# Routed 3x3 convolution and spectral convolution on one core: the cosine operand mixed in single precision, the residual taken from the weights

## The chip, the cores and the metric

The kernel runs on one core of a Trainium2 chip. The metric is the device time of one execution in microseconds (us). The engines are named as the profile names them: PE (TensorE matmuls), PEld (its weight loads), DVE (VectorE), ACT (ScalarE), POOL (GpSimd) and SP (SyncE, which issues all DMAs here).

## The reference, cut to what matters

There are 16 images of 16 channels and 512 x 512 pixels, in fp32. Layer 1 below is the part that the change touches.

```python
# layer 0: x = x + conv3x3(gn(x), kernels mixed from 3 experts by softmax routing) + bias
x = x + _L0_conv_ref(_gn(x), w_experts, bias, fc_w, fc_b)
# layer 1: group norm, 2-D real FFT, a 3x3 convolution over the frequencies (complex weights),
# inverse FFT, and the residual
X  = rfftn(_gn(x), axes=(-2, -1))
Yr = conv(Xr, wr) - conv(Xi, wi) + b_real
Yi = conv(Xr, wi) + conv(Xi, wr) + b_imag
x  = x + irfftn(Yr + i*Yi, axes=(-2, -1))
```

A 3x3 convolution in frequency is, in the image domain, a product with cosines and sines of the pixel's position, so that no FFT is computed: along a row the input stands once plain, once times the cosine and once times the sine, and each of the three is mixed over the 16 channels with weights that depend on the row. The frequencies that a real FFT leaves out bring in a Hilbert transform along the row.

## The kernel before, in words

An image is cut into 64 strips of 8 rows (`D`, `NS`). A strip is one tile of 128 partitions (16 channels x 8 rows) by 512 columns. The loops run over 4 strips at a time (`UN`), `u` is the strip within them, and `v = u % 2` picks one of two buffers. All engines run their own program and meet at semaphores.

**Before the images** the 64 weight blocks of layer 1 are built once (`weights_turn`, `strip_weights`, ACT at L587 and L588, POOL at L337 and L339) and stored to `wj_scratch` in DRAM. Each has 64 plain fp32 columns, and for the cosine and the sine a high and a low fp16 half.

**Each image** goes through four stages.

- `route`: group statistics, softmax over the experts, the mixed 3x3 kernels `wc` and `wh`. Short, serial, between DVE, ACT and PE. The last two strips of the image before are finished inside it (`unfold`).
- Layer 0, `conv_turn`: PE convolves a strip (L440 to L452), ACT and DVE fold its halves together into `x1`, which holds the whole image, and DVE accumulates sums for the next norm.
- The head of layer 1: norm factors, edge terms and bias terms (L462 to L516 on PE, L908 to L1024 on DVE). POOL adds `bterm` to strip 0 of `x1` at L376.
- Layer 1, `mix_turn`, 64 strips. This is the part around the change.

A strip of the mix goes around the engines in this way. ACT normalises `x1` into `xn` (L635, L636). DVE multiplies it by the cosine (`cos_product`, L985, L986) and by the sine (`sin_product`, L990, L991) into `xf`. ACT rounds both to fp16 (`products_high`, L642, L644), DVE subtracts to get the low halves (`products_low`, L996, L998) and releases `x_ready`. PE then does `columns`: for each of 4 parts of the strip, 4 fp32 matmuls (L529; the profile shows an fp32 matmul as two instructions) and 24 fp16 matmuls (L536: cosine and sine, three products of halves each). The 4 matmuls of a round work on 4 row groups of 32 partitions. After it, PE does `rows_back` for the strip before: 4 transposes (L548), 4 fp32 matmuls with `hm` (L553), one fp16 matmul (L556), and releases `y_done`. ACT copies the product from `tps` to `tcols` (L684) and brings the finished strip from PSUM to `yp` (`keep_output`, L671, L673). DVE adds the residual (`unfold`, L808) and unfolds the strip into the output tile (L812, L813), which SP stores (L292). The orders within an engine are fixed:

```python
PE : columns(k), rows_back(k - 1)
ACT: tcols(k), normalise(k + 2), keep_output(k - 1), products_high(k + 2)
DVE: unfold(k - 2), products_low(k + 1), stats(k), cos_product(k + 2), sin_product(k + 2)
SP : load weights(i), store(i - 4), load x of the next image
```

`stats` (L786) is the first pass over the next image; the last image has none. `columns(k)` waits for `x_ready`, for its weights in `wring` (a ring of 4, loaded at L303), and for `t_copied` of the strip before, since `tps` is single. `normalise` waits for `t_done` of the strip whose buffer it writes over.

Of the kernel before, what the change touches and what calls it, by code (L numbers as in the profile page):

```python
# [55 lines left out]
ehalo_zeroed halo_done g1_nps g1_norm bias_added bterm_mm g1_fh g1_fl g1_fm waits_passed consts_loaded orders_built dall_packed bases_built wj_built  # L56
left_edges edges_ready conv_done half_ready fold_done acc_zeroed rows_summed rows_kept sel4_built accc_done accs_done sq_done s_done sj_kept
stats_read x0f_ready xcf_ready xsf_ready xch_ready xsh_ready x_ready t_done t_copied y_done
# [8 lines left out]
def emit(nc, x, e_main, e_halo, bias, fcw, fcb, d_all, gf_raw, em, frow, trig, hmat, hmat16, modt, gavg, ghalo, ident, sel,  # L67
# [3 lines left out]
    with ExitStack() as ctx:  # L71
# [40 lines left out]
        x16 = xparts[:].bitcast(F16).rearrange("k v t (h a b c) -> k v t h a b c", h=2, a=2, b=2)  # L112
        xn = xparts[:, :, 0].rearrange("k v (a b c) -> k v a b c", a=2, b=2)
        wring = sb("wring", [P, UN, WJ])
        whalf = wring[:].bitcast(F16)
        wplain = wring[:, :, 0:NW]
        w16 = whalf[:, :, 2 * NW:6 * NW].rearrange("k v (t h a n) -> k v t h a n", t=2, h=2, a=2)
        wmix = whalf[:, :, 2 * NW:6 * NW].rearrange("k v (t h n) -> k v t h n", t=2, h=2)
# [31 lines left out]
        sel4 = sb("sel4", [P, NF])  # L150
        onesm = sb("onesm", [P, P])
# [18 lines left out]
        def col(i, n=P):  # L170
            return sm[0:n, i:i + 1]
# [156 lines left out]
        def _(pool):  # L328
# [4 lines left out]
            with pool.Fori(0, IT) as it:  # L333
                for u in range(UN):
# [4 lines left out]
                    nc.gpsimd.tensor_tensor(w16[:, v, :, 1], wf[:, v].rearrange("k (a t) n -> k t a n", a=2)[:, 1:3],  # L339
                                            w16[:, v, :, 0], ALU.subtract).then_inc(s["wj_built"], 1)  # L340

            def image(b):
# [41 lines left out]
        def _(pe):  # L384
# [14 lines left out]
            def image(b):  # L399
# [118 lines left out]
                def columns(k, u, count):  # L518
# [3 lines left out]
                    pe.wait_ge(w_loaded[u], count)  # L522
                    pe.wait_ge(s["t_copied"], k + 1)
                    for sg in range(2):
                        for p in range(2):
                            for q in range(4):
                                rows = slice(32 * q, 32 * q + 32)
                                o = W * q + 4 * C * (2 * sg + p)
                                nc.tensor.matmul(tps[:, o:o + 4 * C], xn[rows, v, sg, p], wplain[rows, u],  # L529
                                                 start=True, stop=False)  # L530
                            for t in range(2):
                                for n, (hs, hmv) in enumerate(PAIRS):
                                    for q in range(4):
                                        rows = slice(32 * q, 32 * q + 32)
                                        o = W * q + 4 * C * (2 * sg + p)
# [23 lines left out]
                def mix_turn(it):  # L559
                    for u in range(UN):  # L560
                        k = b * NS + it * UN + u
                        columns(k, u, (b * IT + it + 1) * 16)
# [9 lines left out]
        def _(act):  # L572
# [8 lines left out]
            with act.Fori(0, IT) as it:  # L581
                for u in range(UN):
# [4 lines left out]
                    nc.scalar.activation(wplain[:, u % 2].rearrange("k (a n) -> k a n", a=2), wkinds[:, 0], ACT.Copy)  # L587
                    nc.scalar.activation(w16[:, u % 2, :, 0], wkinds[:, 1:3], ACT.Copy).then_inc(s["wh_ready"], 1)  # L588

            def image(b):  # L590
# [85 lines left out]
                def mix_turn(it):  # L676
                    last = isinstance(it, int) and it == IT - 1
                    for u in range(UN):
# [12 lines left out]
                        if not (last and u >= UN - 2):  # L691
                            products_high(k + 2, v)
# [470 lines left out]
```

## Time and profile before

| | |
|---|---|
| three runs | 9277.84, 9285.00, 9285.94 us; median 9285.0 |
| profiled execution | 9292.59 us, of which the span of instructions is 9290.8 us |
| granted TensorE clock, mean over the span | 0.969 |
| busy share of the span: PE, PEld | 86%, 53% |
| DVE, ACT, POOL | 88%, 60%, 6% |
| DMA | 1160.66 MB, 125 GB/s |

The busy shares are means over stages that have different limits, so they don't say which engine sets the time of a stage. A matmul's end is modelled, and PE's busy time counts overlapping matmuls once. The starts of matmuls and loads are the surer reading, and the prediction goes by differences of starts.

### The profile page before, as it was taken

The page shows a single profiled execution, that of the slowest core. Times are in us where ns is not written, and L with a number is a line of the kernel's source. Part 1 is how long each engine was busy: PE and PEld are TensorE (multiplying, and loading weights), DVE is VectorE, ACT ScalarE, POOL GpSimd, SP SyncE. Part 2 cuts the span into 40 slices and gives each one's busy share as a digit, 9 for nine tenths or more (in the row PEclk, how much of TensorE's full clock was granted, in tenths as well). Part 3 has the DMA queues.
Part 4 walks back from the last instruction along what each step waited for, and adds up shares of the span by engine and source line. Part 5 has one row for each costly group of instructions (what it writes and reads, how often), then busy time and mean ns, then how long its engine had stood idle before and what let it go on. Part 6 is the DMA issues. An engine that isn't in the chain of part 4 may idle for free.

```text
span 9290.8 us, 433191 instructions
## 1 busy us (share of the span) xinstructions
PE 8014.3 (86%) x159170; PEld 4956.6 (53%) x159170; DVE 8163.3 (88%) x25345; ACT 5550.4 (60%) x13698; POOL 572.0 (6%) x2725
## 2 busy tenths in 40 slices
PE   1989889898898988989889798897989889898898
PEld 0374554736547365473645637456374564736547
DVE  6898988989889898898988989888898888988889
ACT  1484664846648475583755737557484664846648
POOL 2100001010000100001000010000100001010000
PEclk9999999999999999999999999999999999999999
DMA  5454444544445444454444544445454454544533
GB/s 152 114 137 129 117 132 112 141 128 117 132 112 143 126 117 130 111 141 126 119 130 112 140 122 124 131 115 135 116 134 129 115 134 111 142 127 115 135 101 94
DMA packets 743466, 1160.66 MB, mean 125 GB/s; under 512 B 108632, under 2 KB 250856, under 8 KB 742968
## 3 DMA queue, kind: packets, MB, share of 16 engines
q1 hardware_dynamic: 743096, 1155.29, 47.3%
q8 instruction: 286, 4.69, 0.2%
q14 instruction: 84, 0.69, 0.0%
HBM read 878.03 MB, written 276.82 MB: 124 GB/s over the span
## 4 chain that ended last, share of the span: by engine, by line
PE 42%; DVE 37%; issue 12%; DMA 3%; DVEq 2%; SPq 2%; ACT 1%; POOL 1%; ACTq 0%; POOLq 0%
PE tps L448 10%; PE tps L440 9%; PE tps L452 8%; DVE xparts L996 7%; DVE yp L808 6%; PE tps L445 5%; DVE xparts L998 5%; DVE acc L986 4%; DVE acc L991 3%; DVE acc L990 3%; PE pj L429 3%; DVE bst L786 2%; DVE acc L985 2%; DVE halo L813 1%; PE tps L529 1%
## 5 line engine op out<-in xcount | busy, mean ns | idle before, releaser
L529 PE MATMUL tps<-wring,xparts 32*128 32x64 f32 x32768 | 1901.6, 295 | 838.2 <-DVE xparts L998 835.6
L529 PEld LDWEIGHTS tps<-wring,xparts 32*128 32x128 f32 x32768 | 1539.4, 188 | 1231.6 <-DVE xparts L998 895.8
L613 ACT ACTIVATE yp<-tps 128x256 f32<-128x256 f32 x1024 | 649.1, 634 | 1850.9 <-PE tps L452 1745.3
L536 PE MATMUL tps<-wring,xparts 32*128 32x64 f16 x98304 | 1694.0, 190 | 34.2 <-issue 33.7
L536 PEld LDWEIGHTS tps<-wring,xparts 32*128 32x128 f16 x98304 | 1647.9, 104 | 38.2 <-issue 38.0
L448 PE MATMUL tps<-xs,wc 128*128 128x512 f32 x2048 | 1125.1, 631 | 0.0
L684 ACT ACTIVATE tcols<-tps 128x1024 f32<-128x1024 f32 x1024 | 1033.8, 1010 | 97.0 <-PE tps L536 94.6
L642 ACT ACTIVATE xparts<-acc 128x512 f16<-128x512 f32 x1024 | 645.5, 630 | 717.8 <-DVE acc L986 717.8
L452 PE MATMUL tps<-xs,wc 128*128 128x512 f32 x2048 | 1044.6, 591 | 0.0
L440 PE MATMUL tps<-xs,wc 128*128 128x512 f32 x2048 | 984.0, 603 | 67.4 <-POOL halo L361 67.0
L900 DVE SCALAR_TENSOR_TENSOR junk<-x,tr 128x128 bf16<-128x128 f32 x4096 | 945.2, 286 | 0.0
L890 DVE SCALAR_TENSOR_TENSOR acc<-x,mod,acc 128x512 f32<-128x512 f32 x1024 | 769.8, 752 | 136.4
L884 DVE SCALAR_TENSOR_TENSOR x<-tps,sm,yp 128x256 f32 x1024 | 493.3, 482 | 429.2 <-ACT yp L613 303.8
L602 ACT ACTIVATE junk<-x,sm 128x256 bf16 x1024 | 491.4, 480 | 486.5 <-DVE x L886 486.5
L893 DVE SCALAR_TENSOR_TENSOR acc<-x,mod,acc 128x512 f32<-128x512 f32 x1024 | 763.7, 746 | 0.0
L448 PEld LDWEIGHTS tps<-xs,wc 128*128 128x128 f32 x2048 | 327.3, 188 | 762.9 <-issue 762.9
L808 DVE TENSOR_TENSOR yp<-yp,x 128x512 f32<-128x512 f32 x1024 | 700.4, 684 | 22.1 <-ACT yp L673 21.7
L996 DVE TENSOR_TENSOR xparts<-acc,xparts 128x512 f16<-128x512 f32 x1024 | 700.9, 684 | 2.5 <-ACT xparts L642 2.5
L786 DVE BATCH_NORM_STATS2 bst<-xs 128x512 f32 (+1 forms) x1024 | 702.8, 686 | 0.2 <-DMA xs<-in_x 0.2
L998 DVE TENSOR_TENSOR xparts<-acc,xparts 128x512 f16<-128x512 f32 x1024 | 700.6, 684 | 0.0
L440 PEld LDWEIGHTS tps<-xs,wc 128*128 128x128 f32 x2048 | 375.9, 190 | 591.0 <-issue 513.3
L452 PEld LDWEIGHTS tps<-xs,wc 128*128 128x128 f32 x2048 | 386.5, 189 | 492.5 <-issue 492.5
(209 smaller groups left out, 13882.9 us busy)
## 6 DMA issues: line engine op xcount, KB each, us to landing
xs<-in_x SPq DMA_DIRECT2D x2048, 256.0 KB, 4.2
out<-halo SPq DMA_DIRECT2D x1024, 256.0 KB
halo<-in_x SPq DMA_DIRECT2D x3072, 64.0 KB, 2.2
wring<-wj_scratch SPq DMA_DIRECT2D x1024, 128.0 KB, 4.1
wj_scratch<-wring SPq DMA_DIRECT2D x64, 128.0 KB, 2.4
x<-in_d_all SPq DMA_DIRECT2D x1, 1152.0 KB
x<-in_e_main SPq DMA_DIRECT2D x1, 576.0 KB
x<-in_e_halo SPq DMA_DIRECT2D x12, 24.0 KB
```

What stands on the lines that cost most here:

```text
L440: nc.tensor.matmul(cps[u], wc[:, 0], xs[:, u // 2, u % 2, 0:W], start=True, stop=False)
L448: one = nc.tensor.matmul(cps[w], wc[:, 1], xs[:, w // 2, w % 2, 1:1 + W], start=False, stop=False)
L452: nc.tensor.matmul(cps[w], wc[:, 2], xs[:, w // 2, w % 2, 2:2 + W], start=False, stop=True).then_inc(s["conv_done"], 1)
L529: nc.tensor.matmul(tps[:, o:o + 4 * C], xn[rows, v, sg, p], wplain[rows, u], start=True, stop=False)
L536: last = nc.tensor.matmul(tps[:, o:o + 4 * C], x16[rows, v, 1 + t, hs, sg, p], wmix[rows, u, t, hmv], start=False, stop=(t, n) == (1, 2))
L684: nc.scalar.activation(tcols[:, v].rearrange("k m (q n) -> k q m n", q=4), tps[:].rearrange("k (q m n) -> k q m n", q=4, n=2 * C)[:, :, 0: ...
L786: nc.vector.bn_stats(bst[:, i], xs[:, v, w, 1:1 + W]).then_inc(s["stats_read"], 1)
L808: tt(yp[:, v], yp[:, v], x1[:, i], ALU.add).then_inc(s["yr_ready"], 1)
L890: stt(acc[:, 1], xf, mod[:, 0, bass.ds(i, 1)], acc[:, 1], ALU.mult, ALU.add).then_inc(s["accc_done"], 1)
L900: last = stt(junk2[:, 2 * t + p], x1[:, i, 1, p], 1.0, tr[:, t, p], ALU.mult, ALU.mult, accum_out=sjt[:, 2 * t + p, u:u + 1])
L996: tt(x16[:, v, 1, 1], xf[:, 1], x16[:, v, 1, 0], ALU.subtract)
L998: tt(x16[:, v, 2, 1], xf[:, 2], x16[:, v, 2, 0], ALU.subtract).then_inc(s["x_ready"], 1)
```

## The change

- The cosine product stays fp32. DVE writes it straight into `xparts` (`xw[:, v, 1]`), with no high and low halves: one ACT conversion and one DVE subtraction per strip are gone. The cosine's weights are stored in fp32 beside the plain ones.
- In `columns` each of the 4 parts now has 8 fp32 matmuls (plain and cosine, next to each other) and 12 fp16 matmuls (sine), where it had 4 and 24.
- The residual addition of `unfold` (L808) is gone, but for strip 0, where `bterm` is added in its place; POOL's addition at L376 is gone. The residual now comes out of the plain fp32 product: `back`, an identity over the channels scaled by the standard deviation (one new DVE instruction in the head), is added by POOL to the first 32 columns of each strip's plain weights after they are loaded. `columns` waits for this (`w_ready`) in place of the load.
- The mean that the norm takes away is given back in `bj` (L1005 becomes an addition of `MU1`).
- The sine product now goes ahead of the cosine product in DVE's order.
- The build of the weights: ACT makes 128 fp32 and 64 fp16 columns instead of 64 and 128, POOL subtracts 64 columns instead of 128.

```diff
-        w16 = whalf[:, :, 2 * NW:6 * NW].rearrange("k v (t h a n) -> k v t h a n", t=2, h=2, a=2)
+        wfull = wring[:, :, 0:2 * NW].rearrange("k v (t a n) -> k v t a n", t=2, a=2)
+        w16 = whalf[:, :, 4 * NW:6 * NW].rearrange("k v (h a n) -> k v h a n", h=2, a=2)
...
-                pool.wait_ge(s["x0f_ready"], b * NS + 1)
-                nc.gpsimd.tensor_tensor(x1[:, 0], x1[:, 0], bterm[:], ALU.add).then_inc(s["bias_added"], 1)
-                pool.wait_ge(s["bias_added"], b + 1)
+                pool.wait_ge(s["r_ready"], b + 1)
                 settle(pool)
+                with pool.Fori(0, IT) as it:
+                    for u in range(UN):
+                        pool.wait_ge(w_loaded[u], (b * IT + it + 1) * 16)
+                        settle(pool)
+                        nc.gpsimd.tensor_tensor(wfull[:, u, 0, 0], wfull[:, u, 0, 0], back[:], ALU.add).then_inc(
+                            s["w_ready"], 1)
...
-                    pe.wait_ge(w_loaded[u], count)
+                    pe.wait_ge(s["w_ready"], k + 1)
                     pe.wait_ge(s["t_copied"], k + 1)
                     for sg in range(2):
                         for p in range(2):
-                            for q in range(4):
-                                nc.tensor.matmul(tps[:, o:o + 4 * C], xn[rows, v, sg, p], wplain[rows, u],
-                                                 start=True, stop=False)
                             for t in range(2):
-                                for n, (hs, hmv) in enumerate(PAIRS):
-                                    for q in range(4):
-                                        last = nc.tensor.matmul(tps[:, o:o + 4 * C], x16[rows, v, 1 + t, hs, sg, p],
-                                                                wmix[rows, u, t, hmv], start=False,
-                                                                stop=(t, n) == (1, 2))
+                                for q in range(4):
+                                    last = nc.tensor.matmul(tps[:, W * q + o:W * q + o + 4 * C], xw[rows, v, t, sg, p],
+                                                            wplain[rows, u, t], start=t == 0, stop=False)
+                            for n, (hs, hmv) in enumerate(PAIRS):
+                                for q in range(4):
+                                    last = nc.tensor.matmul(tps[:, W * q + o:W * q + o + 4 * C], x16[rows, v, hs, sg, p],
+                                                            wmix[rows, u, hmv], start=False, stop=n == 2)
...
-                tt(yp[:, v], yp[:, v], x1[:, i], ALU.add).then_inc(s["yr_ready"], 1)
-                dve.wait_ge(s["yr_ready"], k + 1)
+                if isinstance(i, int) and i == 0:
+                    tt(yp[:, v], yp[:, v], bterm[:], ALU.add).then_inc(s["yr_ready"], 1)
+                    dve.wait_ge(s["yr_ready"], b + 1)
...
+                ts(back[:], same[:], col(SD1), SW, ALU.mult, ALU.mult).then_inc(s["r_ready"], 1)
...
-                def products_low(k, v):
-                    dve.wait_ge(s["xcf_ready"], k + 1)
-                    dve.wait_ge(s["xch_ready"], k + 1)
-                    tt(x16[:, v, 1, 1], xf[:, 1], x16[:, v, 1, 0], ALU.subtract)
+                def cos_product(k, v):
+                    tt(xw[:, v, 1, 0], xn[:, v, 1], tr[:, 0], ALU.mult)
+                    tt(xw[:, v, 1, 1], xn[:, v, 0], tr[:, 0], ALU.mult)
+
+                def sines_low(k, v):
+                    dve.wait_ge(s["xsf_ready"], k + 1)
                     dve.wait_ge(s["xsh_ready"], k + 1)
-                    tt(x16[:, v, 2, 1], xf[:, 2], x16[:, v, 2, 0], ALU.subtract).then_inc(s["x_ready"], 1)
+                    tt(x16[:, v, 1], xf[:, 2], x16[:, v, 0], ALU.subtract).then_inc(s["x_ready"], 1)
...
-                nc.vector.tensor_copy(q[:, 0, 0], pj[:, 0:NS]).then_inc(s["g1_jt"], 1)
+                ts(q[:, 0, 0], pj[:, 0:NS], col(MU1), None, ALU.add).then_inc(s["g1_jt"], 1)
```

## Rows read from the trace of the kernel before

**Rows 1.** Busy time by stretch: length, then each engine's busy us, PEclk, DMA share.

```profile
776.00:1005.00 229.00, 225.65 (x779) 76.29 (x780) 196.50 (x839) 92.46 (x321) 29.00 (x155) 1.00 0.47 124
...
1047.07:1318.44 271.37, 218.28 (x8320) 192.22 (x8320) 265.36 (x591) 224.11 (x472) 0.00 (x0) 1.00 0.54 142
9024.66:9277.79 253.13, 225.46 (x8603) 198.85 (x8602) 242.91 (x547) 235.93 (x488) 0.00 (x0) 1.00 0.39 94
```

**Rows 2.** Who waited for whom in 1060 to 1310 us: total us, times, longest.

```profile
PE tps L529 <- DVE xparts L998: 49.0, 54, 1.0
```

**Rows 3.** Timeline of DVE over one strip of the mix: start us, length us.

```profile
1099.38 0.68 DVE L808 TENSOR_TENSOR yp<-yp,x 128x512 f32<-128x512 f32 x1
...
1100.10 0.43 DVE L812 TENSOR_TENSOR halo<-yp 128x256 f32<-128x256 f32 x1
...
1100.78 0.69 DVE L996 TENSOR_TENSOR xparts<-acc,xparts 128x512 f16<-128x512 f32 x1
...
1101.38 0.69 DVE L998 TENSOR_TENSOR xparts<-acc,xparts 128x512 f16<-128x512 f32 x1
...
1103.92 0.69 DVE L808 TENSOR_TENSOR yp<-yp,x 128x512 f32<-128x512 f32 x1
```

**Rows 4.** Timeline of PE over the same strip, clock at 1.00.

```profile
1102.31 0.45 PE L529 MATMUL tps<-wring,xparts 32*128 32x64 f32 x8 [1.03 <-DVE xparts L998]
1102.57 0.36 PE L536 MATMUL tps<-wring,xparts 32*128 32x64 f16 x24
1102.75 0.48 PE L529 MATMUL tps<-wring,xparts 32*128 32x64 f32 x8
1103.00 0.36 PE L536 MATMUL tps<-wring,xparts 32*128 32x64 f16 x20
...
1104.72 1.06 PE L553 MATMUL pj<-hm,tcols 128*128 128x128 f32 x8
1105.61 0.38 PE L556 MATMUL pj<-f,wring 128*128 128x512 f16 x1
```

**Rows 5.** Timeline of PE at a strip that it begins without a wait.

```profile
5610.18 0.38 PE L556 MATMUL pj<-f,wring 128*128 128x512 f16 x1
5610.49 0.45 PE L529 MATMUL tps<-wring,xparts 32*128 32x64 f32 x8
```

**Rows 6.** The page's groups of the two kinds of `columns`: busy us, mean ns.

```profile
L529 PE MATMUL tps<-wring,xparts 32*128 32x64 f32 x32768 | 1901.6, 295 | 838.2 <-DVE xparts L998 835.6
...
L536 PE MATMUL tps<-wring,xparts 32*128 32x64 f16 x98304 | 1694.0, 190 | 34.2 <-issue 33.7
```

**Rows 7.** Timeline of PE at the first three strips of image 1 (clock 0.50).

```profile
1027.09 0.70 PE L529 MATMUL tps<-wring,xparts 32*128 32x64 f32 x8
1027.57 0.54 PE L536 MATMUL tps<-wring,xparts 32*128 32x64 f16 x24
1027.91 0.68 PE L529 MATMUL tps<-wring,xparts 32*128 32x64 f32 x8
...
1031.92 0.70 PE L529 MATMUL tps<-wring,xparts 32*128 32x64 f32 x8 [1.41 <-DVE xparts L998]
...
1038.45 0.48 PE L529 MATMUL tps<-wring,xparts 32*128 32x64 f32 x8
```

**Rows 8.** Timeline of ACT: the copy of `tps` after that strip.

```profile
1104.57 1.01 ACT L684 ACTIVATE tcols<-tps 128x1024 f32<-128x1024 f32 x1
```

**Rows 9.** Timeline of SP: the load of a strip's weights.

```profile
1103.13 0.34 SPq L303 DMA_DIRECT2D wring<-wj_scratch  x1
```

**Rows 10.** The page's DMA issues: count, KB each, us to landing.

```profile
wring<-wj_scratch SPq DMA_DIRECT2D x1024, 128.0 KB, 4.1
```

**Rows 11.** POOL's groups of instructions: busy us, mean ns.

```profile
L339 POOL TENSOR_TENSOR wring<-x,wring 128x128 f16<-128x128 f32 x64 | 27.7, 434 | 0.6
...
L376 POOL TENSOR_TENSOR x<-x,bterm 128x512 f32<-128x512 f32 x16 | 20.3, 1266 | 321.0 <-ACT xparts L636 321.0
```

**Rows 12.** The chain that ended last, between two images.

```profile
1331.32 4.54 DMA out<-halo
```

More of the change, by code:

```diff
@@ L55 @@
 SEMS = """
-ehalo_zeroed halo_done g1_nps g1_norm bias_added bterm_mm g1_fh g1_fl g1_fm waits_passed consts_loaded orders_built dall_packed bases_built wj_built
+ehalo_zeroed halo_done g1_nps g1_norm bterm_mm g1_fh g1_fl g1_fm waits_passed consts_loaded orders_built dall_packed bases_built wj_built
 left_edges edges_ready conv_done half_ready fold_done acc_zeroed rows_summed rows_kept sel4_built accc_done accs_done sq_done s_done sj_kept
-stats_read x0f_ready xcf_ready xsf_ready xch_ready xsh_ready x_ready t_done t_copied y_done
+stats_read x0f_ready xsf_ready xsh_ready x_ready t_done t_copied w_ready r_ready y_done
 yp_ready yr_ready y_out_ready wf_ready wh_ready
@@ L150, in emit @@
         sel4 = sb("sel4", [P, NF])
+        same = sb("same", [P, 2 * C])
+        back = sb("back", [P, 2 * C])
         onesm = sb("onesm", [P, P])
@@ L516, in image, with columns @@
                 settle(pe)
-                def columns(k, u, count):
+                def columns(k, u):
                     v = u % 2
                     pe.wait_ge(s["x_ready"], k + 2)
-                    pe.wait_ge(w_loaded[u], count)
+                    pe.wait_ge(s["w_ready"], k + 1)
                     pe.wait_ge(s["t_copied"], k + 1)
@@ L561, in mix_turn @@
                         k = b * NS + it * UN + u
-                        columns(k, u, (b * IT + it + 1) * 16)
+                        columns(k, u)
                         if not (isinstance(it, int) and it == 0 and u == 0):
@@ L833, in route @@
                 if finish:
-                    unfold(n * NS - NS - 2, NS - 2, 0, (n * (NS // 2) - NS // 2) * 16)
-                    unfold(n * NS - NS - 1, NS - 1, 1, (n * (NS // 2) - NS // 2) * 16)
+                    unfold(b - 1, n * NS - NS - 2, NS - 2, 0, (n * (NS // 2) - NS // 2) * 16)
+                    unfold(b - 1, n * NS - NS - 1, NS - 1, 1, (n * (NS // 2) - NS // 2) * 16)
                 dve.wait_ge(s["g0_sd"], n)
@@ L1015, in image @@
                 ts(sm[:, JFE:JFE + 2], sm[:, JFE:JFE + 2], -2.0 * SF / W, None, ALU.mult).then_inc(s["g1_jf"], 1)
-                products_low(b * NS, 0)
+                sines_low(b * NS, 0)
+                sin_product(b * NS + 1, 1)
                 cos_product(b * NS + 1, 1)
-                sin_product(b * NS + 1, 1)
                 dve.wait_ge(s["g1_fl"], n)
@@ L1024, in image @@
                 stt(f16[:], flow, fsel[:, 1:2], fhigh, ALU.mult, ALU.add).then_inc(s["f_ready"], 1)
-                dve.wait_ge(s["bias_added"], b + 1)
                 def mix_turn(it):
@@ L1034, in mix_turn @@
                         if not (first and u < 2):
-                            unfold(k - 2, i - 2, v, (b * (NS // 2) + it * 2 + (u - 2) // 2 + 1) * 16)
+                            unfold(b, k - 2, i - 2, v, (b * (NS // 2) + it * 2 + (u - 2) // 2 + 1) * 16)
                         if not (last and u == UN - 1):
-                            products_low(k + 1, 1 - v)
+                            sines_low(k + 1, 1 - v)
                         if more:
@@ L1046, in image @@
                 else:
-                    unfold(b * NS + NS - 2, NS - 2, 0, ((b + 1) * (NS // 2)) * 16)
-                    unfold(b * NS + NS - 1, NS - 1, 1, ((b + 1) * (NS // 2)) * 16)
+                    unfold(b, b * NS + NS - 2, NS - 2, 0, ((b + 1) * (NS // 2)) * 16)
+                    unfold(b, b * NS + NS - 1, NS - 1, 1, ((b + 1) * (NS // 2)) * 16)
             route(0, False)
```

53 lines of the change are left out of this document (25 added, 28 removed).

## The prediction, made before the kernel was run

> **What bounds the kernel now.** I read the busy time by stretch first, with the cuts laid at PE's first matmul of a strip. In layer 0 PE is busy for 225.65 of 229.00 us [rows 1]; the change leaves that stage alone. The stretch from strip 4 to strip 63 of an image's mix holds 8320 PE instructions, which is 59 strips of 141, in 271.37 us: 4.60 us per strip, of which DVE is busy 265.36/59 = 4.50 and PE 3.70. The same stage of the last image, from strip 2 to strip 63 (8603/141 = 61 strips), takes 253.13/61 = 4.15 us per strip. There DVE has no `stats` to do.
>
> The view of waits says whose turn it is: in all 54 strips of the stretch PE waits for `products_low` [rows 2]. The timeline of DVE shows it back to back: `unfold` begins at 1099.38 and again at 1103.92, and what lies between is its own work [rows 3]. So DVE sets the mix of 15 images, and the question is how far the strip can shrink before another engine holds it.
>
> PE's own length of a strip is read from starts. From the first fp32 matmul of `columns` at 1102.31 to the last matmul of `rows_back` at 1105.61 it is 3.30 us [rows 4]; where the next strip is already there PE begins it 0.31 us after that matmul [rows 5]. That makes 3.61 us, against a pitch of 4.60: PE has 1.0 us to spare in each strip.
>
> The last image's 4.15 us is neither PE's length nor quite DVE's (4.60 less 0.60 for `stats`, 4.0). It is a round trip over two strips: `columns(k)`, copy and `normalise` on ACT, the products, `unfold`, `products_low`, `columns(k + 2)`. Two strips are 8.30 us, and I take that as the measured length of this round.
>
> **The change, part by part, per strip.**
>
> DVE loses L808, which holds it from 1099.38 to 1100.10, 0.72 us, and one of two subtractions, 1100.78 to 1101.38, 0.60 us [rows 3]. Its strip falls from 4.60 to 3.28 us. ACT loses one conversion of about 0.6 us from a load that was not the bound. These two pay nothing beyond the point at which PE takes over.
>
> PE gains work. In a part of `columns` the fp16 rounds begin at 1102.57 and the next fp32 round at 1102.75: six rounds in 0.18 us, 0.03 each. The fp32 round begins at 1102.75 and the first fp16 one at 1103.00: 0.25 us for one round of four fp32 matmuls (0.26 in the first part) [rows 4]. The change takes three fp16 rounds away, 0.09 us, and puts a second fp32 round right behind the first. No row shows two of them adjacent. From above it costs 0.26, as when it is embedded among fp16 rounds. From below I take L553: eight fp32 instructions in a row, 1104.72 to 1105.61, 0.111 us each [rows 4]; a fp32 matmul is two instructions, so a round whose loads follow each other at that pace costs 0.22. Cheaper than that could only be if the loads ran behind other work altogether; nothing in a row speaks for it. I take 0.22, since fp32 behind fp32 is what L553 shows, and the change of kind is already paid by the first round. Four parts: 4 x (0.22 - 0.09) = 0.52 us; with 0.26 it would be 0.68. PE's strip becomes 3.61 + 0.52 = **4.13 us**, or 4.29.
>
> In starts an fp32 round costs 8 times an fp16 one at the same 64 moving columns, so I put its price on the loads. The Trainium skill, "TensorE: Matmul & The Clock Gate", section "LDWEIGHTS (loading the stationary operand)", says a load takes its column count divided by 1.2 GHz, whatever the rows; the trace's 0.111 agrees within 4%. For 128 columns that is 107 ns, so two per matmul would make the second round 0.214, PE's strip 4.11 and, over 976 strips, the forecast some 25 us lower.
>
> Is anything now longer than 4.13? DVE at 3.28: no. The two-strip round loses L808 and one subtraction and gains 0.52 in `columns`: 8.30 - 0.72 - 0.60 + 0.52 = 7.50, 3.75 per strip: no. The sine now goes first, so that ACT's conversion runs beside the cosine product. The copy of `tps` must end before the next `columns`: it takes 1.01 us and began 0.27 us after `columns` (1104.30) [rows 8], while PE is in `rows_back` from 1104.2 for 1.7 us: hidden with 0.3 us left, and if ACT came later than that it would lengthen each strip one to one. New is POOL's addition between the weights' landing and `columns`. For its price I use POOL's own rows: 512 fp32 columns 1.27 us, 128 mixed ones 0.43 [rows 11], a slope of 2.2 ns per column, thus some 0.22 us for 32 columns, 0.4 with the semaphores (bounds 0.15 and 0.43). SP issued the load 1.8 us after its `y_done` [rows 9], the landing takes 4.1 [rows 10], so weights plus addition are ready 1.8 + 0.3 + 4.1 + 0.4 = 6.6 us after the `y_done` that frees the slot. `columns` needs them two strips and a start later, 2 x 4.13 + 0.3 = 8.6. Covered, with 2 us left. If the cover went, half of the excess would lie on each strip. Behind POOL's addition nothing is queued but the next image's clearing of `acc`, which waits for that image's end anyway.
>
> **Per image.** Before, strips 2 to 63 took 271.37 plus 8.62 from strip 2 (1038.45) to strip 4 (1047.07) [rows 1, 7], 279.99 us. After, 61 x 4.13 = 251.9. Gain 28.1. Against it stand:
>
> - The first two strips run at a granted clock of 0.50. There an fp32 round takes 0.48 us (1027.09 to 1027.57) and the six fp16 rounds 0.34 (1027.57 to 1027.91) [rows 7], so a strip costs 4 x (0.47 - 0.17) = 1.2 us more. Strip 1 waited until 1031.92 for its operand, which hides 0.4 of the first; `rows_back` then falls partly beyond 1038.4, where the clock is full again, and gets 1 us back. I take -1.0 (bounds 0 and -2).
> - `columns` of strip 63 itself: -0.5.
> - Two `unfold` without L808 inside `route`, ahead of the store (4.54 us) on which the next image's halo loads wait [rows 12]: 2 x 0.72 = +1.4.
> - `back` in the head's serial chain: -0.1. POOL's addition at L376 goes, worth nothing: `bias_added` had long been there.
>
> That is 28.1 - 1.0 - 0.5 + 1.4 - 0.1 = 27.9 us, in 15 images 418. In the last image the mix was at 4.15 already: 253.13 - 251.9 = 1.2, less 1.5, plus 0.7 at the end: about 0. The build of the weights is a serial chain in which L339 (0.43) shrinks by 64 columns x 2.2 ns = 0.14; two buffers take turns, so 64 x 0.14 / 2 = 4 us.
>
> Sum: 9292.6 (the profiled execution; its span is 9290.8) - 418 - 4 = 8871. The profiled execution lay 7.6 us above the median of the runs, so the forecast for the median is 9285.0 - 422 = **8863 us**.
>
> With 0.26 for the adjacent round: 976 x 0.16 = 156 us more, 9019. With the start-up loss at its other bound 15 us either way.
>
> **The rivals.**
>
> A. *PE's strip is 4.13, but the copy of `tps` comes out from under `rows_back`.* `columns(k + 1)` can't start before it. Its cover is the thinnest in the sum, 0.3 us. If ACT's remaining conversion, some 0.6 us long, falls just ahead of the copy in each strip, the copy ends 0.6 later and 0.3 of it lies open: 976 x 0.3 = 293, 9156 us; half of it if it falls so in half of the strips. Against it: ACT has 1.0 us more room in a strip than its work takes, and the conversion waits for the sine, which is early in the strip. Chance 0.13 (the weights behind POOL, with 2 us of cover, are counted in).
>
> B. *An fp32 round behind an fp32 round doesn't overlap with it; slower.* By the page's groups PE is busy 1901.6 us with 4096 fp32 rounds (8 instructions each), 0.464 per round, and 1694.0 us with 24576 fp16 rounds, 0.069 [rows 6]. If that busy time is what each costs, PE's strip is 3.61 + 4 x (0.464 - 3 x 0.069) = 4.64 us. That is 15 x 61 x 0.04 = 37 us more than now and 61 x 0.49 = 30 in the last image: about 9285 + 67 - 4 = 9348 us. It decides where the second round passes 0.34 by starts, since PE's strip is then over 4.60. Against it: L553 shows fp32 behind fp32 at 0.22 for two instructions [rows 4]. Chance 0.05.
>
> C. *PE is the bound, but cheaper.* Fewer instructions, 125 per strip for 141, and a second fp32 load that starts while the first round still streams: 0.19 per round would make 4.01: 8746 us. Chance 0.08.
>
> D. *It moves nothing*, because the freed DVE time only turns into waits of the same length. Against it: PE has 1.0 us per strip to give. Chance 0.02.
>
> The forecast itself, PE as the bound with a round between 0.21 and 0.27, has 0.72; its own range is 8825 to 9030. The range for 8 in 10 reaches toward A: 8820 to 9090. A measurement of this kernel can tell about 0.2%, 19 us. Faster by more than that: the forecast, A and C, 0.93; within it 0.02; slower 0.05.
>
> **What the profile after would show.** PE should be back to back in the mix, with 4.13 us from strip to strip in all 16 images alike, no wait for L998's successor, and the wait moved to DVE and ACT; 0.47 us from the first fp32 round of a part to its first fp16 round, where it was 0.25; the mix stretch of image 1 some 28 us shorter, layer 0 at its 229 us. If the interval is 0.5 and more, the round is dearer than L553's loads; if PE still waits at the start of `columns`, the one that came last (ACT's copy, or POOL) is what I have priced wrongly at nothing.

## The result, and the profile after

Four runs of the changed kernel took 8796.80, 8800.85, 8823.99 and 8830.86 us, median 8812.4; the kernel before, in the same rounds, 9285.5. The ratio is 0.9487, 95% interval 0.9471 to 0.9504: faster by 473 us, where the forecast had 422. The profiled execution is the fastest of the four, 15.6 us under their median, while the one of before lay 7.6 above its own; so 23 us of any difference between the two traces are scatter.

The page of the kernel after: busy time by engine, the chain that ended last, and the groups that answer to [rows 6] and [rows 11] (busy us, mean ns, idle before).

```profile
PE 8380.3 (95%) x142786; PEld 5405.2 (61%) x142786; DVE 6972.1 (79%) x23330; ACT 5056.7 (57%) x12674; POOL 867.8 (10%) x3733
...
PE 89%; DMA 3%; SPq 2%; issue 2%; DVE 2%; POOL 1%; ACT 0%; DVEq 0%; POOLq 0%; ACTq 0%
...
L538 PE MATMUL tps<-wring,xparts 32*128 32x64 f32 x65536 | 2486.4, 283 | 26.9 <-ACT tcols L688 19.4
...
L385 POOL TENSOR_TENSOR wring<-wring,back 128x32 f32<-128x32 f32 x1024 | 320.6, 315 | 4350.0 <-DMA wring<-wj_scratch 4073.0
```

PE idled 838 us ahead of the first fp32 matmuls [rows 6], now 27. The chain runs through PE for 89% of the span. Lines have moved: fp32 matmuls of `columns` L529 to L538, fp16 L536 to L543, `rows_back` L548, L553, L556 to L554, L559, L562, the copy of `tps` L684 to L688.

Busy time by stretch, answering to [rows 1]: strips 2 to 9 and 9 to 61 of image 1, then strips 2 to 63 of the last image. The columns are length, PE, PEld, DVE, ACT, POOL, granted clock, DMA share.

```profile
1007.90:1038.89 30.99, 30.30 (x877) 27.27 (x876) 23.43 (x55) 22.94 (x49) 1.96 (x7) 0.94 0.51 136
1038.89:1250.47 211.58, 211.58 (x6501) 192.41 (x6501) 174.83 (x416) 173.14 (x365) 17.15 (x51) 1.00 0.61 161
...
8534.32:8782.54 248.22, 248.22 (x7626) 225.72 (x7625) 164.75 (x426) 202.20 (x425) 15.05 (x60) 1.00 0.38 96
```

PE is busy in every one of 211.58 us over 52 strips: **4.069 us per strip**, where it was 4.60. The last image has the same pitch, 248.22/61 = 4.069, from 4.15. The forecast had 4.13 for both.

PE's timeline over one strip, answering to [rows 4, 5].

```profile
1099.92 0.67 PE L538 MATMUL tps<-wring,xparts 32*128 32x64 f32 x16
1100.42 0.27 PE L543 MATMUL tps<-wring,xparts 32*128 32x64 f16 x12
1100.50 0.65 PE L538 MATMUL tps<-wring,xparts 32*128 32x64 f32 x16
...
1101.62 0.65 PE L538 MATMUL tps<-wring,xparts 32*128 32x64 f32 x16
1102.10 0.27 PE L543 MATMUL tps<-wring,xparts 32*128 32x64 f16 x12
1102.30 0.66 PE L554 MATMUL pj<-idm,tcols 128*128 128x128 f32 x4
...
1103.68 0.38 PE L562 MATMUL pj<-f,wring 128*128 128x512 f16 x1
1103.99 0.67 PE L538 MATMUL tps<-wring,xparts 32*128 32x64 f32 x16
```

From the first fp32 round of a part to its first fp16 round are 0.48 us (forecast 0.47), `rows_back` and the step to the next strip are as before (1.386 and 0.309), and PE waits for nothing. `columns`, from its first matmul to the first transpose, is 2.374 us (the median; 958 of 1008 strips lie within 1 ns of it), against 1.926 before: **+0.448, where the sum had +0.52**.

Who waits for whom in 1060 to 1300 us, answering to [rows 2]: total, times, longest.

```profile
POOL wring L385 <- DMA wring<-wj_scratch: 183.0, 49, 4.1
DVE acc L993 <- ACT xparts L642: 34.6, 49, 0.7
ACT tcols L688 <- PE tps L543: 29.0, 50, 1.5
...
ACT xparts L648 <- DVE acc L994: 8.7, 49, 0.2
```

In none of these strips does PE wait for DVE or ACT. Now the others wait, in a line that begins at PE: ACT for the end of `columns`, DVE for `normalise` on ACT, and ACT again, 0.2 us, for the sine product.

### The profile page after: what moved, and what is told of

Read it like the earlier page. It is cut to its first block, busy times and chain, and to the rows that moved or that the text cites. A ratio compares the mean times of both kernels' runs of the same rounds, so it can differ in the third digit from the quotient of the medians.

```text
span 8795.0 us, 398344 instructions
## 1 busy us (share of the span) xinstructions
PE 8380.3 (95%) x142786; PEld 5405.2 (61%) x142786; DVE 6972.1 (79%) x23330; ACT 5056.7 (57%) x12674; POOL 867.8 (10%) x3733
## 4 chain that ended last, share of the span: by engine, by line
PE 89%; DMA 3%; SPq 2%; issue 2%; DVE 2%; POOL 1%; ACT 0%; DVEq 0%; POOLq 0%; ACTq 0%
PE tps L538 24%; PE tps L456 10%; PE tps L448 10%; PE tps L460 8%; PE tps L453 5%; PE pbf L559 5%; PE pj L559 5%; PE tps L543 4%; PE pbf L554 4%; PE pj L554 3%; PE pj L437 3%; DMA xs<-in_x 1%; SPq L287 1%; PE pbf L562 1%; PE pj L562 1%
## 5 line engine op out<-in xcount | busy, mean ns | idle before, releaser
L538 PE MATMUL tps<-wring,xparts 32*128 32x64 f32 x65536 | 2486.4, 283 | 26.9 <-ACT tcols L688 19.4
L538 PEld LDWEIGHTS tps<-wring,xparts 32*128 32x128 f32 x65536 | 2276.3, 191 | 353.7 <-issue 348.5
L688 ACT ACTIVATE tcols<-tps 128x1024 f32<-128x1024 f32 x1024 | 1049.4, 1025 | 673.7 <-PE tps L543 673.7
L543 PE MATMUL tps<-wring,xparts 32*128 32x64 f16 x49152 | 1111.8, 190 | 0.0
L993 DVE TENSOR_TENSOR acc<-xparts,tr 128x256 f32<-128x256 f32 x1024 | 435.5, 425 | 814.6 <-ACT xparts L642 813.2
L543 PEld LDWEIGHTS tps<-wring,xparts 32*128 32x128 f16 x49152 | 1069.1, 113 | 0.0
L385 POOL TENSOR_TENSOR wring<-wring,back 128x32 f32<-128x32 f32 x1024 | 320.6, 315 | 4350.0 <-DMA wring<-wj_scratch 4073.0
L1003 DVE TENSOR_TENSOR xparts<-acc,xparts 128x512 f16<-128x512 f32 x1024 | 695.4, 679 | 2.5 <-ACT xparts L648 2.5
```

The costliest lines, as they stand in the source:

```text
L538: last = nc.tensor.matmul(tps[:, W * q + o:W * q + o + 4 * C], xw[rows, v, t, sg, p], wplain[rows, u, t], start=t == 0, stop=False)
L543: last = nc.tensor.matmul(tps[:, W * q + o:W * q + o + 4 * C], x16[rows, v, hs, sg, p], wmix[rows, u, hmv], start=False, stop=n == 2)
L688: nc.scalar.activation(tcols[:, v].rearrange("k m (q n) -> k q m n", q=4), tps[:].rearrange("k (q m n) -> k q m n", q=4, n=2 * C)[:, :, 0: ...
L1003: tt(x16[:, v, 1], xf[:, 2], x16[:, v, 0], ALU.subtract).then_inc(s["x_ready"], 1)
```

## The experiments

**1 and 2. The residual alone, the cosine alone.** In the first the cosine keeps its fp16 halves (`columns` as in the kernel before), only the residual moves into the weights. In the second the cosine is fp32, and `unfold` adds the residual again. The cuts below, and all that follow, are against the kernel after.

```diff
 # residual alone: columns and the products as before
-                                    last = nc.tensor.matmul(..., xw[rows, v, t, sg, p], wplain[rows, u, t], ...)
+                                nc.tensor.matmul(tps[:, o:o + 4 * C], xn[rows, v, sg, p], wplain[rows, u], ...)
+                    tt(x16[:, v, 1, 1], xf[:, 1], x16[:, v, 1, 0], ALU.subtract)
 # cosine alone: the residual as before
+                tt(yp[:, v], yp[:, v], x1[:, i], ALU.add).then_inc(s["yr_ready"], 1)
-                        nc.gpsimd.tensor_tensor(wfull[:, u, 0, 0], wfull[:, u, 0, 0], back[:], ALU.add)
```

> Only the residual half of the change: no residual addition in unfold, POOL adds the scaled identity to the plain weights, the cosine stays in two fp16 halves. Theory 1 (a strip of the mix is the longest of PE's strip, DVE's strip and half of the two-strip round): PE 3.61, DVE 4.60 - 0.72 = 3.88, round (8.30 - 0.72)/2 = 3.79, so 3.9 us per strip against 4.07 of the changed kernel; 976 x 0.18 = 175 us under it, some 8620 us, ratio to before 0.93. Theory 2 (both halves of the change earn their part of the gain, the fp32 cosine too): the residual half alone stays above the changed kernel, 8900 to 9050 us, ratio 0.96 to 0.975.

> Only the cosine half: fp32 cosine on PE, no cosine conversion on ACT and no cosine subtraction on DVE; the residual is still added in unfold from x1. Theory 1: PE 4.07, DVE 4.60 - 0.60 = 4.00, round (8.30 - 0.60 + 0.46)/2 = 4.08, so 4.1 us per strip and some 8820 us, ratio 0.95, almost all of the full change. Theory 2 (each half gives a part of its own): 4.3 to 4.4 us per strip, 9020 to 9110 us, ratio 0.975.

The residual alone took 8817.8 us, ratio 0.9470 (0.9455 to 0.9485); the cosine alone 8869.1, 0.9532 (0.9518 to 0.9545). The pitch was 4.056 and 4.087 us. So either half gives nearly the whole gain: the residual alone is not to be told from the full change (0.9487). For the cosine alone the expected 4.1 us per strip came. For the residual alone both theories missed: it was neither the 8620 us of the first nor the 8900 to 9050 of the second.

With the residual alone PE's strip is still 3.62 us, and it is not PE that holds 4.056. DVE's and ACT's timelines of that kernel over one strip:

```profile
1101.59 0.68 DVE L794 BATCH_NORM_STATS2 bst<-xs 128x512 f32 x1
1102.36 0.43 DVE L995 TENSOR_TENSOR acc<-xparts,tr 128x256 f32<-128x256 f32 x1
```

```profile
1100.36 1.01 ACT L690 ACTIVATE tcols<-tps 128x1024 f32<-128x1024 f32 x1
1101.27 0.59 ACT L641 ACTIVATE xparts<-x,sm 128x256 f32 x1
1101.77 0.50 ACT L642 ACTIVATE xparts<-x,sm 128x256 f32 x1
...
1103.22 0.63 ACT L648 ACTIVATE xparts<-acc 128x512 f16<-128x512 f32 x1 [0.17 <-DVE acc L996]
1103.88 0.63 ACT L650 ACTIVATE xparts<-acc 128x512 f16<-128x512 f32 x1
1104.42 1.00 ACT L690 ACTIVATE tcols<-tps 128x1024 f32<-128x1024 f32 x1
```

Read it as a ring: the copy at 1100.36, `normalise` behind it on ACT, the first product on DVE at 1102.36 (0.77 after the start of `stats`, where 0.60 would do), the two conversions on ACT, and the next copy at 1104.42. It closes after one strip, 4.06 us. The reading as a ring is taken from this trace; no run varied it by itself. Two figures agree with it. In the last image, where DVE has no `stats` and 0.60 us less to do, this kernel's strip still takes 4.00 us (strips 9 to 61), so DVE's own work is not what holds it there. And in the full change one conversion is out of the ring, and it falls under PE's 4.07: the kernel of experiment 4, with the same one conversion, takes 3.39 us per strip. The prediction had named a round over two strips instead, with 3.75 us per strip for the change, and 3.79 in the expectation for this run.

**3. The cosine's fp32 round away from the plain one.** Order in a part: plain fp32, sine fp16, cosine fp32.

```diff
                             for t in range(2):
                                 for q in range(4): ... xw[rows, v, t, sg, p], wplain[rows, u, t] ...
+                                if t == 1:
+                                    continue
+                                for n, (hs, hmv) in enumerate(PAIRS): ... the sine's fp16 rounds ...
```

> The changed kernel with the cosine's fp32 round moved behind the three fp16 rounds of each part, so that it no longer follows the plain fp32 round of its own part (it now stands ahead of the next part's plain round, so three of four pairs are still adjacent, and one more change of kind per strip remains). Theory 1 (an fp32 round costs its loads, 0.22 us, whatever stands ahead, the change of kind 0.03): 4.07 to 4.10 us per strip, 8797 to 8840 us. Rival (it is adjacency that makes the second round cheap, or dear): a part's length moves by more than 0.03 us, and the strip by 0.1 or more, 8900 us or 8700 us.

It took 8856.8 us, 0.9518 (0.9502 to 0.9533), with `columns` at 2.401 and the pitch at 4.096: 0.027 us per strip more, which is the upper edge of what was expected; the time is 17 us above its range. The fp32 rounds of neighbouring parts come together here, so the run does not take fp32 rounds apart altogether; it shows that the same rounds in another order cost nearly the same.

**4. No cosine round** (the cosine's product is left out of PE's sum).

```diff
-                            for t in range(2):
+                            for t in range(1):
```

> The changed kernel with the cosine's fp32 round left out of columns (this leaves the cosine product out of the result; DVE still computes it). It measures the price of that round while PE's other rounds stand as they are. Theory 1: the fp32 rounds of a part shorten from 0.48 to 0.25 us by starts, columns by 4 x 0.22 = 0.9 us, PE's own strip becomes 3.2 us and the bound passes to DVE at 3.3 to 3.5 us or to the two-strip round; mix from strip 2 to strip 63 near 205 to 215 us, whole kernel near 8150. Rival (the cover was thin: copy of tps or the weights behind POOL hold the strip): the strip stays above 3.8 us, and the waits name ACT's copy or POOL.

The timeline of PE in it, one strip:

```profile
1102.55 0.45 PE L538 MATMUL tps<-wring,xparts 32*128 32x64 f32 x8
1102.82 0.27 PE L543 MATMUL tps<-wring,xparts 32*128 32x64 f16 x12
1102.91 0.43 PE L538 MATMUL tps<-wring,xparts 32*128 32x64 f32 x8
...
1103.84 0.27 PE L543 MATMUL tps<-wring,xparts 32*128 32x64 f16 x12
1104.03 0.66 PE L554 MATMUL pbf<-idm,tcols 128*128 128x128 f32 x4
```

`columns` is 1.481 us. The second fp32 round of the change therefore costs (2.374 - 1.481)/4 = **0.223 us**, the 0.22 of the forecast. The same kernel beside the one before gives the other price: the cosine's three fp16 rounds cost (1.926 - 1.481)/4 = 0.111 us per part, where the forecast had taken 0.09. One execution took 8062.0 us (some 8150 expected), at 3.39 us per strip. There PE waits for DVE's subtraction in 216 strips and for POOL's addition in 161, so the next bounds lie close together.

**5. The sine's fp16 rounds twice** (the sine's share doubled), on top of the change.

```diff
-                            for n, (hs, hmv) in enumerate(PAIRS):
+                            for n, (hs, hmv) in enumerate(PAIRS + PAIRS):
```

> The changed kernel with the sine's three fp16 rounds done twice in each part of columns (the sine term enters the result twice). It measures what three fp16 rounds cost when they are added to a part. In the kernel before, leaving three out shortened columns by (1.926 - 1.481)/4 = 0.111 us per part on average, where the prediction took 0.09 from one part's starts. Theory 1 (0.09 in the first three parts and 0.19 in the last, where the row groups finish apart): columns grows from 2.374 to 2.82 us, the strip from 4.07 to 4.51. Rival (0.09 in every part, and the missing 0.07 us of the prediction lies in something else): columns 2.73, strip 4.43 us.

One execution: 9428.7 us, pitch 4.513, `columns` 2.819: +0.445 for the four parts, the same 0.111 per part from the other side. The 2.82 of its first theory came, but that theory put the whole excess into the last part for a reason that the next two runs tested.

**6 and 7. Where does the 0.111 come from?** The three rounds twice in one part only: the first, or the last (the sine's share doubled in that part).

```diff
+                            again = 3 if (sg, p) == (0, 0) else 0        # (1, 1) for the last part
-                            for n, (hs, hmv) in enumerate(PAIRS):
+                            for n, (hs, hmv) in enumerate(PAIRS + PAIRS[:again]):
```

> The kernel after, with the three fp16 rounds of the sine multiplied a second time in the first of the four parts of columns alone, so the sine's share of that part is doubled. Theory 1 (three more fp16 rounds in the middle of columns cost what they show in starts there, 0.10 us; more only where the full-width transposes follow): columns 2.374 + 0.10 = 2.47 us, strip 4.17, the first part 0.67 where it was 0.56, the last part unchanged at 0.68; time 8812 + 1024 x 0.10 = about 8915 us. Theory 2 (three rounds cost the same 0.11 wherever they stand, and the last part is merely longer by a fixed amount): columns 2.485, 8926 us, and above all the same in this kernel as in the one with the rounds in the last part.

> The kernel after, with the three fp16 rounds of the sine multiplied a second time in the last of the four parts of columns alone. Theory 1: 12 fp16 matmuls take 0.20 us there up to the first transpose and 24 took 0.38 in the kernel before, so the rounds cost 0.18 us: columns 2.55, strip 4.25, time about 8812 + 1024 x 0.18 = 8996 us, some 80 us more than with the rounds in the first part. Theory 2: columns 2.485 and 8926 us, as with the rounds in the first part.

Both theories fell. `columns` came to 2.513 us with the rounds in the first part (+0.139) and 2.462 with them in the last (+0.088): the first part is the dearer place. One execution each, 9059.7 and 8957.3 us. PE's timelines, first in the kernel with the rounds in the first part:

```profile
1105.23 0.35 PE L544 MATMUL tps<-wring,xparts 32*128 32x64 f16 x24
1105.41 0.70 PE L538 MATMUL tps<-wring,xparts 32*128 32x64 f32 x16
1105.88 0.27 PE L544 MATMUL tps<-wring,xparts 32*128 32x64 f16 x8
1105.97 0.30 PE L538 MATMUL tps<-wring,xparts 32*128 32x64 f32 x1
1105.98 0.20 PE L544 MATMUL tps<-wring,xparts 32*128 32x64 f16 x3
...
1107.00 0.32 PE L544 MATMUL tps<-wring,xparts 32*128 32x64 f16 x12
1107.25 0.66 PE L555 MATMUL pj<-idm,tcols 128*128 128x128 f32 x4
```

and then with the rounds in the last part:

```profile
1105.04 0.65 PE L538 MATMUL tps<-wring,xparts 32*128 32x64 f32 x16
1105.51 0.35 PE L544 MATMUL tps<-wring,xparts 32*128 32x64 f16 x24
1105.80 0.66 PE L555 MATMUL pbf<-idm,tcols 128*128 128x128 f32 x4
```

In the first, the matmuls are out of the program's order from the second part on: an fp32 matmul of the next part starts (1105.97) while four fp16 matmuls of this part have yet to start (1105.98 and 1106.01). The profile does not name row groups; I read it as the row groups being out of step. The end pays for it: the same 12 fp16 matmuls that take 0.20 us up to the transposes in the kernel after take 0.25 here (1107.00 to 1107.25). The transposes use all 128 rows, and in all these kernels the first one starts 0.119 us behind the start of the last fp16 matmul. In the second, nothing follows the six rounds but the transposes, the groups are in step, and 24 matmuls take 0.29: three more rounds for 0.09.

The starts of the first four fp32 matmuls of a part, one for each row group by the program's order, measure how far out of step they are (from the first of the four to the fourth, median of 848 strips, parts 1 to 4): 20, 20, 20, 20 ns in the kernel after and with the rounds in the last part; 20, 53, 72, 72 with the rounds in the first part, where 72 - 20 is the 0.05 us that the end pays; 20, 53, 75, 97 in the kernel before, whose row groups are thus 0.08 us further out of step already where the last part begins.

So three fp16 rounds cost 0.088 us, as forecast, and besides that a strip pays for row groups out of step: 0.05 us when one part of six rounds is followed by an fp32 round (0.139 - 0.088), and 0.445 - 4 x 0.088 = 0.093 when three are. Why six rounds ahead of an fp32 round spread the groups, and three do not, no run here tested. The kernel before is of the kind with three. Four rows of it that the prediction did not show:

```profile
1103.60 0.30 PE L529 MATMUL tps<-wring,xparts 32*128 32x64 f32 x1
1103.60 0.22 PE L536 MATMUL tps<-wring,xparts 32*128 32x64 f16 x4
...
1103.85 0.45 PE L536 MATMUL tps<-wring,xparts 32*128 32x64 f16 x24
1104.23 0.66 PE L548 MATMUL pj<-idm,tcols 128*128 128x128 f32 x4
```

Here 24 fp16 matmuls of the last part take 0.38 us to the transposes, against 0.29 for the same 24 in the last kernel above. The change removes this 0.09 with the rounds.

**8. No addition on POOL** (the residual is left out).

```diff
-                        nc.gpsimd.tensor_tensor(wfull[:, u, 0, 0], wfull[:, u, 0, 0], back[:], ALU.add).then_inc(
-                            s["w_ready"], 1)
-                    pe.wait_ge(s["w_ready"], k + 1)
+                    pe.wait_ge(w_loaded[u], count)
```

> The changed kernel without POOL's addition to the weights; columns waits for the load itself (the residual is left out of the result). Theory 1 (the addition is covered by two microseconds and its hold on DVE by DVE's slack): no change, ratio 0.947 to 0.950, 4.069 us per strip. Rival (it lies on the path or slows DVE enough to matter): 0.1 to 0.3 us per strip, ratio under 0.938.

It took 8812.9 us, 0.9488 (0.9474 to 0.9503), pitch 4.069: no difference. POOL's addition is wholly covered.

**9. PE kept busy in the head.** Eight matmuls whose output nobody reads (into `pf`, 128x512) stand between the head's own, to see whether the mix's first two strips then start at the full clock.

```diff
                         for t in range(3):
                             last = nc.tensor.matmul(pbf[...], rf[:, t, sg, p], fwt[:, 3 + t], ...)
+                        keep_warm(1, pf)
                 last.then_inc(s["g1_aps"], 1)
+                keep_warm(2, pf)
...
                 last.then_inc(s["g1_jfs"], 1)
+                keep_warm(2, pf)
```

> The changed kernel with 8 more filler matmuls of 512 fp16 columns on PE in the head of layer 1 (into a bank that nobody reads at that point), among and behind the small matmuls after which the granted clock falls to 1.2 GHz for 17 to 20 us in each image. Theory 1 (the clock falls for want of work in that place, and stays up with it): the head and the first two strips lose their half-clock stretch, 7 to 9 us per image against 1.7 us of filler, 90 to 110 us in all: some 8710 us, ratio 0.937. Rival (the fall does not depend on these fillers): 16 x 1.7 = 27 us slower, 8840 us, ratio 0.951.

8832.6 us, 0.9506 (0.9493 to 0.9519): nothing gained, as the rival had it (8840). Busy time of this kernel in the head of image 1 (from its first matmul that reads `acc`) and in its strips 0 and 1, in the head of image 3, and in the head and strips 0 and 1 of image 12:

```profile
978.84:1001.29 22.45, 22.37 (x116) 12.91 (x112) 13.20 (x71) 6.03 (x13) 1.08 (x4) 0.93 0.17 46
1001.29:1014.59 13.30, 12.09 (x239) 11.25 (x238) 6.82 (x15) 6.50 (x12) 0.00 (x0) 0.50 0.01 2
2062.97:2090.26 27.29, 27.21 (x115) 15.23 (x112) 13.20 (x71) 6.04 (x13) 1.08 (x4) 0.75 0.16 38
6944.70:6965.60 20.90, 20.82 (x115) 12.09 (x111) 13.20 (x71) 6.03 (x13) 1.08 (x4) 1.00 0.20 51
6965.60:6976.17 10.57, 8.78 (x239) 7.95 (x238) 6.74 (x15) 6.50 (x12) 0.00 (x0) 0.77 0.01 3
```

and the head of image 1 in the kernel after:

```profile
973.33:994.77 21.44, 21.36 (x107) 12.82 (x103) 13.20 (x71) 6.03 (x13) 1.08 (x4) 0.82 0.16 46
```

In image 1 the head is granted 0.93 in place of 0.82 and takes 1.0 us longer with its eight more matmuls. Image 1 is not typical: in nine of the 16 images the head was granted 0.74 to 0.78, and its mean length in this trace is 24.9 us against 20.6 in the kernel after (this execution lay 23 us above the run's median). Strips 0 and 1 ran at 0.50 to 0.52 in 14 images, with PE busy in 12 of their 13 us; only in images 12 and 15, whose heads had the full clock throughout, did they get 0.77 and 0.70. So the fillers did not keep the clock up, as the first theory had it.

**10. Two kinds of strips.** Experiments 1 and 2 left two kernels with different bounds: fp32 cosine, held by PE at 4.07 with DVE at 3.4; fp16 cosine, held by DVE and ACT at 4.06 with PE at 3.62. Here even strips mix the cosine in fp32 and odd strips in fp16 halves.

```diff
-                            for t in range(2):
+                            for t in range(2 - v):
                                 ... fp32: plain, and the cosine in even strips ...
-                            for n, (hs, hmv) in enumerate(PAIRS):
+                            for t in range(1 - v, 2):
+                                for n, (hs, hmv) in enumerate(PAIRS):
                                     ... fp16: the sine, and the cosine in odd strips ...
+                    if v == 1:
+                        tt(x16c[:, v, 1, 1], xf[:, 1], x16c[:, v, 1, 0], ALU.subtract)
```

> The residual as in the changed kernel; the cosine in fp32 for even strips and in two fp16 halves for odd strips, weights stored to match. Theory 1 (three engines share the load over two strips): PE (4.07 + 3.62)/2 = 3.85, DVE 3.28 and 3.88 plus gaps, 3.75 on average, the ring of ACT's copy, normalise, DVE's product, ACT's conversions 3.4 and 4.0, 3.7 on average: 3.85 to 3.90 us per strip, 16 x 61 x 0.2 = 195 us under the changed kernel, some 8620 us, ratio 0.927. Rival (buffers hold one strip only, so each strip takes the longest of its own bounds): 4.07 and 4.05, ratio 0.947 as now.

It took **8664.5 us, 0.9317 (0.9305 to 0.9330)**, 148 us less than the change and clear of its interval. The pitch is 3.844 us (median over pairs of strips), the mean of 4.069 and 3.62. Some 8620 us were expected; it would be faster by some 9 us per image if strips 2 to 9 ran at that pitch (below).

## Why the prediction came out as it did

**What bounds: right.** PE sets the strip in all 16 images, with no wait for DVE in the mix, and 0.48 us in a part where 0.47 was forecast.

**The step that failed is the term of PE's strip, 4 x (0.22 - 0.09) = 0.52 us: it was sized too large.** It measured 0.448. Both prices in it were right, 0.223 and 0.088. What it lacked is a third part, 0.093 us per strip, that the kernel before lost because its row groups fell out of step before the transposes (experiments 4 to 7): 4 x (0.223 - 0.088) - 0.093 = 0.447. The starts of the first two parts, from which the price was taken, don't show it; the last part up to the first transpose did, and wasn't read. One sign stood in [rows 4]: in the second part only 20 of the 24 fp16 matmuls are ahead of the next fp32 one. The strip is 4.069 instead of 4.13, and 61 x 16 x 0.061 = 60 us follow.

**Image 1 was taken for the mean.** The 279.99 us from strip 2 to strip 63 are the lowest of 15 images; their mean in the same trace is 282.3 (280.0 to 286.1). That is 15 x 2.3 = 35 us of gain not counted. Stage by stage, mean of 15 images where not said otherwise, from the starts of `columns`:

| stage | before | after | change, all images | forecast |
|---|---|---|---|---|
| to the first strip of image 0 | 457.5 | 454.2 | -3 | -4 |
| strips 0 to 2 | 11.15 | 13.18 | +30 | +15 |
| strips 2 to 63 | 282.3 | 249.6 | -490 | -421 |
| strip 63 to the next image's strip 0 | 276.9 | 275.0 | -29 | -12 |
| last image: strips 0 to 2; 2 to 63; the rest | 11.4; 253.1; 13.0 | 13.1; 248.2; 12.4 | -4 | 0 |
| sum | | | -496 | -422 |

The -69 between the third row's figures are 15 x 61 x 0.061 = 56 from the strip, 35 from image 1, less 15 x 1.4 = 21 that the kernel after loses itself in strips 2 to 9. The start at the half clock cost 2.0 us per image where 1.0 was taken and 2 was the bound: the copy of `tps` is open between strips 0 and 1 (PE waits 1.21 us for it there in every image), which the sum had not seen.

```profile
PE tps L538 <- ACT tcols L688: 19.4, 16, 1.2
```

The fourth row gave 1.1 us per image more than forecast, and not where it was forecast. From `columns` of strip 63 to the first matmul of layer 0 it is 24.5 us before and after, so the 1.4 us of the two `unfold` is not to be seen. The head, from its first matmul that reads `acc`, went from 22.5 to 20.7 us, its mean granted clock from 0.79 to 0.86. The residual alone has 21.1 us at 0.84, the cosine alone 22.4 at 0.79. So this gain goes with the residual's half; why the clock is higher there was not tested.

**The rivals.** A, the copy of `tps` uncovered: it didn't come, beyond that one place. ACT is at the copy before PE is done and waits for it:

```profile
1101.24 0.63 ACT L648 ACTIVATE xparts<-acc 128x512 f16<-128x512 f32 x1 [0.17 <-DVE acc L994]
1102.44 1.02 ACT L688 ACTIVATE tcols<-tps 128x1024 f32<-128x1024 f32 x1 [0.57 <-PE tps L543]
```

The copy ends at 1103.46, 0.53 us ahead of the next `columns`; 0.3 was forecast. B, rounds that don't overlap: no, 0.223 and not 0.34. C, a cheaper round: no, 0.223 and not 0.19. The strip did come out cheaper than forecast, but because what left it was dearer than its starts showed, 0.111 us per part for three fp16 rounds. D, nothing moves: no.

The forecast by the Trainium skill's rule ("TensorE: Matmul & The Clock Gate", section "LDWEIGHTS (loading the stationary operand)": a load takes its columns divided by 1.2 GHz) was 0.214 per round; measured are 0.223, 4% more, the same 4% by which 0.111 us per load lie over the rule's 107 ns. By that rule the strip is 4.11, so the rule doesn't account for the miss either.

**POOL and the weights: right.** The addition took 0.315 us (0.22 taken, bounds 0.15 and 0.43), and taking it out changed nothing. DVE waits 34.6/49 = 0.71 us a strip, which leaves it 4.07 - 0.71 = 3.36 of work (3.28 forecast). The build of the weights, from POOL's first subtraction to the end of its last, went from 126.7 to 123.6 us: 3 of the forecast 4.

**The round over two strips: wrong, at no cost here.** What held the fp16 cosine's strip near 4.06 reads as a ring over one strip (experiment 1). It decided nothing in the change, but by that reading it is why the residual alone did no better than the full change.

## What to carry to other kernels

Where matmuls of a few row groups run side by side, price a group of them from its first start to the first start of the next instruction that uses all rows: the starts within the sequence leave out what the groups lose against each other. Take a stage's time from all its repetitions, not from one: image 1 misled the sum, and would have misled experiment 9. And where two versions of a step are held by different engines, try them in turn: alone, neither went below 4.05 us in the first 15 images, and in turn they took 3.84.

## What the runs showed of the hardware that was not expected

**Stalls of PE early in an image's mix.** The kernel with two kinds of strips loses 9 us per image in strips 2 to 9 (36.3 us against 7 x 3.844 = 26.9). PE's timeline at strip 5 of image 1 (1008.48 is its start), then the busy time of the stretches from strip 3 on:

```profile
1010.03 0.44 PE L552 MATMUL tps<-wring,xparts 32*128 32x64 f16 x24
1014.45 1.12 PE L565 MATMUL pbf<-idm,tcols 128*128 128x128 f32 x4 [3.98 <-issue]
```

```profile
1000.48:1008.48 8.00, 7.75 (x268) 6.98 (x267) 7.64 (x18) 7.28 (x16) 0.55 (x1) 1.00 0.66 168
1008.48:1017.00 8.52, 4.54 (x141) 4.42 (x141) 4.96 (x13) 3.68 (x8) 0.51 (x2) 0.78 0.52 142
1017.00:1024.00 7.00, 7.00 (x124) 6.29 (x123) 2.71 (x5) 3.77 (x8) 0.62 (x1) 0.50 0.31 80
```

PE stands still for 3.98 us, and nothing that the profile shows held it ("issue"). Behind the stall the granted clock is 0.50, the half level, though PE is then busy without a gap. What strips 2 to 9 take per image beyond seven times their kernel's pitch, mean of 15 images, with the PE matmuls of a strip:

| kernel | matmuls per strip | loss, us |
|---|---|---|
| no cosine round | 93 | 1.2 |
| after | 125 | 1.4 |
| cosine alone; cosine's round moved | 125 | 2.9; 2.8 |
| residual alone | 141 | 5.2 |
| sine twice in the last part; in the first | 137 | 5.3; 7.9 |
| two kinds of strips | 125 and 141 | 9.4 |
| sine twice in all parts | 173 | 10.5 |

The kernel before, with 141 and DVE as its bound, lost 1.7. So the loss is larger with more matmuls in a strip, though not by their number alone. The stalls lie in strips 2 to 7: with the residual alone, PE stood still for over 0.5 us without a releaser 36 times in the 16 images, 13 of them in strip 3 and 11 in strip 4; in the kernel before 24 times, 11 in strip 3. What PE waits for there no run tested. For the change it means that it also starts well: a part of the gain, some 4 us per image against the residual alone, comes from there.

**The half clock with PE busy.** In strips 0 and 1 of all 16 images of the kernel after, the granted clock is 0.50 to 0.53, with PE busy in 12 of 13 us. In strip 2 it is mostly full again (0.86 to 1.00), but in image 7 that strip runs at 0.50 too and takes 7.60 us. With work added to the head (experiment 9) strips 0 and 1 had 0.77 and 0.70 in two images of 16; the kernel before, without it, has 0.65 in two of its own.
